# A Hough transform layer and a wavelet block on eight cores: the second projection in three parts

**Profiler page.** The page is one execution under the profiler, slowest core; times in us unless marked ns, Lnnn a source line. Parts: engine busy times, 40 slices in busy tenths (PEclk is TensorE's granted clock), DMA queues, the critical chain, the costliest instruction groups (busy, mean ns, idle before and its releaser), DMA issues.

```text
span 112.3 us, 2668 instructions; the slowest of 8 cores (111.1 to 112.3 us)
## 1 busy us (share of the span) xinstructions
PE 97.0 (86%) x1094; PEld 67.4 (60%) x1094; DVE 66.7 (59%) x159; ACT 51.2 (46%) x96; POOL 21.6 (19%) x60
## 2 busy tenths in 40 slices
PE   6953998998999999999989999999996999896600
PEld 4310257994859979954479997577622248784400
DVE  0014259996957925856599901974049997634780
ACT  0004058835264105556599403970067995832300
POOL 7700000000230000059600191002005921000000
PEclk9999999999999999999999999999999999999996
DMA  0998999999999999994079999940000000000023
GB/s 15 118 307 250 296 325 308 317 340 311 310 316 337 298 292 334 334 338 181 19 219 225 302 277 314 353 199 6 0 6 0 0 0 0 0 0 0 6 99 100
DMA packets 6655, 20.90 MB, mean 186 GB/s; under 512 B 1128, under 2 KB 1520, under 8 KB 6384
## 3 DMA queue, kind: packets, MB, share of 16 engines
q1 hardware_dynamic: 6064, 17.45, 49.9%
q0 software_dynamic: 432, 3.12, 9.1%
q10 hardware_dynamic: 144, 0.13, 0.3%
HBM read 20.17 MB, written 0.52 MB: 184 GB/s over the span
## 4 chain that ended last, share of the span: by engine, by line
PE 63%; DVE 18%; DMA 8%; ACT 4%; issue 3%; SPq 1%; DVEq 0%
PE psum L665 13%; PE psum L749 12%; PE psum L653 11%; PE psum L607 9%; DVE X L1345 8%; DMA X<-x 8%; PE psum L576 6%; PE psum L834 2%; PE psum L618 1%; PE psum L630 1%; DVE mix L396 1%; PE psum L593 1%; DVE rT L1200 1%; DVE vst L1353 1%; PE psum L852 1%
## 5 line engine op out<-in xcount | busy, mean ns | idle before, releaser
L653 PE MATMUL psum<-ht,w_rho_r 128*128 128x360 f32 (+1 forms) x72 | 13.4, 337 | 0.5 <-ACT ht L942 0.5
L653 PEld LDWEIGHTS psum<-ht,w_rho_r 128*128 128x128 f32 x72 | 11.9, 188 | 2.7 <-issue 1.4
L749 PE MATMUL psum<-tiles,zT 128*128 128x288 f32 (+9 forms) x84 | 12.9, 314 | 0.4 <-ACT zT L942 0.4
L749 PEld LDWEIGHTS psum<-tiles,zT 128*128 128x128 f32 x84 | 12.0, 189 | 2.0 <-ACT zT L942 1.3
L607 PE MATMUL psum<-ring,rT 128*128 128x160 f32 (+7 forms) x96 | 11.9, 278 | 0.2 <-ACT rT L942 0.2
L607 PEld LDWEIGHTS psum<-ring,rT 128*128 128x128 f32 x96 | 11.1, 191 | 0.5 <-ACT rT L942 0.4
L576 PE MATMUL psum<-X,wto 128*32 128x512 f32 x32 | 8.4, 597 | 3.3 <-DMA X<-x 3.3
L665 PE MATMUL psum<-pad_i,w 32*32 32x512 f32 x288 | 10.3, 596 | 0.0
L665 PE MATMUL psum<-pad,w 32*32 32x512 f32 x288 | 10.3, 598 | 0.0
L1067 ACT ACTIVATE devs<-X,small 128x1024 f32<-128x1024 f32 (+1 forms) x8 | 8.3, 1042 | 1.6 <-DVE small L1350 1.2
L1345 DVE SCALAR_TENSOR_TENSOR X<-psum,vec,X 128x1024 f32<-128x1024 f32 (+1 forms) x8 | 8.7, 1147 | 0.4 <-PE psum L790 0.4
(11 more groups left out here) (183 smaller groups left out, 155.5 us busy)
## 6 DMA issues: line engine op xcount, KB each, us to landing
X<-x SPq DMA_DIRECT2D x7, 512.0 KB, 14.6
early_piece<-rest SPq DMA_DIRECT2D x4, 512.0 KB, 14.4
piece_raw<-rest SPq DMA_DIRECT2D x4, 512.0 KB, 13.0
piece_votes<-rest SPq DMA_DIRECT2D x4, 512.0 KB, 8.1
piece_z<-rest SPq DMA_DIRECT2D x3, 512.0 KB, 10.4
tiles<-votet POOLq DMA_DIRECT2D x1, 1084.0 KB, 13.3
tiles<-votet POOLq DMA_DIRECT2D x1, 1082.0 KB, 19.0
tiles<-votet POOLq DMA_DIRECT2D x1, 880.0 KB, 10.4
```

The costliest lines, as they stand in the source:

```text
L653: mm = nc.tensor.matmul(o[:, :, c0:c0 + CSEG + pads], w_rho_r[:, wl, s, :], ht4[:, hl, b, :, CZ - CSEG - pads:CZ], start=(first and s == 0 ...
L749: return nc.tensor.matmul(bank[NR * g + r][:, :].rearrange("p (y x) -> p y x", x=WW)[:, y0:y1, x0:x1], zT[:, g, c, l, w, :, :].rearrange(" ...
```

**Starting point.**

| | before |
|---|---|
| median of 3 runs | 114.87 us |
| the profiled execution: its own time / span of its slowest core | 114.14 us / 112.3 us |
| TensorE matmuls busy | 97.0 us (86% of the span), 1094 instructions |
| TensorE weight loads busy | 67.4 us |
| VectorE / ScalarE / GpSimd busy | 66.7 / 51.2 / 21.6 us |
| one matmul instruction of the projection (L576), mean | 597 ns |
| share of the chain that ended last | TensorE 63%, VectorE 18%, DMA 8%, ScalarE 4% |
| granted clock of TensorE, eight cores | 0.967 to 0.992 |
| spans of the eight cores | 111.1 to 112.3 us |

**Task.**

```python
y = conv1x1(x, W_to, b_to)                     # 128 -> 32 channels ("projection")
total = jnp.maximum(vote.sum(axis=0), 1.0)
ht = jnp.einsum('bcp,pq->bcq', relu(y).reshape(B, 32, P), vote) / total   # Hough sums
z = conv over the 89 rho rows of ht, 9 taps, 32 -> 32 channels            # "rho conv"
z = relu(batchnorm(z, gamma_f, beta_f))        # statistics over all 8 images
iht = jnp.einsum('bcq,pq->bcp', relu(z)..., vote) / 32                    # back
h2 = conv 3x3 of concat([y, iht]) + b_cat
out = batchnorm(x + conv1x1(h2, W_from, b_from))
# then a second layer: Haar transform, gates, projection, inverse transform, + identity
```

**Change tried.** The projection of the second four images is issued in three parts. Image 0 of the group goes ahead of `spread(0)`, image 1 behind it, and images 2 and 3 stay where the whole was. It writes banks 0 and 1, those of the first two chunks of the Hough sums, in place of 4 and 5, and so it waits for two `ht_norm` in place of two `ht4_lo`. The filler ahead of `spread(0)` is gone, with its wait. `rho_conv(1)` writes bank 2 in place of 0, and the second group's Hough sums wait in addition until the projection's banks are copied (`y_sb`). The readers of the projection's banks take the group's pair.

```diff
-WARM_START, WARM_SPREAD, WARM_V, WARM_NORM = 4, 2, 3, 6
+WARM_START, WARM_V, WARM_NORM = 4, 3, 6
...
-Y_BANKS, RT_BANKS = (4, 5), (6, 7)
+Y_BANKS, RT_BANKS = ((4, 5), (0, 1)), (6, 7)
 HOUGH_BANKS, TOTAL_BANKS, SPREAD_BANKS = (0, 1, 2), (3, 6, 7), (4, 5, 6, 7)
-Z_BANKS = (3, 0, 3, 3, 0, 1, 2, 3)
+Z_BANKS = (3, 2, 3, 3, 0, 1, 2, 3)
...
             def project_in(g, order):
                 if g:
 
-                    pe.wait_ge(sem("ht4_lo"), 2)
+                    pe.wait_ge(sem("ht_norm"), 2)
                 for j, h in order:
...
-                    mm = nc.tensor.matmul(bank[Y_BANKS[h]][CW * j:CW * j + CW, :], wto[:, :],
+                    mm = nc.tensor.matmul(bank[Y_BANKS[g][h]][CW * j:CW * j + CW, :], wto[:, :],
                                           X[:, J * g + j, 512 * h:512 * h + 512], start=True, stop=True,
                                           tile_position=(0, CW * j))
...
                 hough(0, c, 1)
-            pe.wait_ge(sem("ht_norm"), 1)
-            warm_ones(WARM_SPREAD, TOTAL_BANKS[0])
+
+            project_in(1, [(0, h) for h in range(2)])
             spread(0)
+            project_in(1, [(1, h) for h in range(2)])
             rho_conv(0)
             rho_conv(1)
-            project_in(1, [(j, h) for h in range(2) for j in range(J)])
+            project_in(1, [(j, h) for h in range(2) for j in range(2, J)])
             rho_conv(2, terms=((0, 0), (1, 0)))
             transposes_r(1)
             rho_conv(2, terms=((0, 1),))
             pe.wait_ge(sem("z_sb"), 2)
+            pe.wait_ge(sem("y_sb"), 4)
             for c in range(NCH):
                 hough(1, c, 0)
                 hough(1, c, 1)
```

More of the change, by code:

```diff
@@ L677, in _ @@
             pe.wait_ge(sem("ident_ok"), 1)
-            warm_ones = lambda n, o: keep_clock(n, bank[o][:, 0:256], ones[:, :], ones[:, 0:1].to_broadcast([128, 256]))
             transposes_r(0, (0,))
@@ L953, in to_pad @@
                 nc.scalar.activation(pad[:, g, 1 + 16 * h:17 + 16 * h, 1:1 + WW],
-                                     bank[Y_BANKS[h]][:, :].rearrange("p (r c) -> p r c", c=WW), **how).then_inc(sem(done), 1)
+                                     bank[Y_BANKS[g][h]][:, :].rearrange("p (r c) -> p r c", c=WW), **how).then_inc(sem(done), 1)
             def iht_to_pad(i, done, banks=0):
@@ L1193, in relu_y @@
                 V.tensor_scalar(r_sb[:, 512 * h:512 * h + 512].rearrange("p (q r c) -> p r q c", q=NC, r=BR),
-                                bank[Y_BANKS[h]][:, :].rearrange("p (r q c) -> p r q c", q=NC, c=BC), vec[:, V_BTO:V_BTO + 1], 0.0,
+                                bank[Y_BANKS[g][h]][:, :].rearrange("p (r q c) -> p r q c", q=NC, c=BC), vec[:, V_BTO:V_BTO + 1], 0.0,
                                 ALU.add, ALU.max).then_inc(sem("r_done"), 1)
```

**Effect.** The kernel now needs 1.4% more time.

The changed kernel takes 116.49 us (median of 10 runs, 115.89 to 117.82), the kernel before 114.75 us in the same comparison (median of 10, 114.35 to 116.82). The ratio is 1.0139, 95% interval 1.0103 to 1.0175: slower by 1.2 to 2.0 us. A few executions of a kernel run some per cent longer than the rest; the medians hold all executions, the ratios leave those out, so a ratio is not quite the quotient of two medians.

The account below looks back on a forecast made before the run. TensorE was taken to bound the stretch: part one 1.75 less 0.87 hidden, part two 1.75 less 0.54, part three 0, at most 2.1 us; less 0.3 for overlap, on 114.87, gave 116.7 us, range 115.7 to 117.5.

Parts of the forecast that it names:

- the step that missed: Where one projection part meets work on other columns, some overlap was estimated to take 0.3 us off the added 2.1.
- the two holes: TensorE around the first spread: 0.87 us of filler ahead, 0.54 us wait behind; parts there add about 0.9 and 1.2.
- an image projected alone holds TensorE as long as four: Second group's projection: one image's four matmuls share 32 columns, go one after the other, and cost about 1.75 us.
- The rival that the prediction named: Projection matmuls of one image 0.12 us apart: two parts fit the holes, third halves, about 113.9 us; no separate chance.
- TensorE is the bound, so all of it counts: Last Hough sums through rho convolutions: time added to TensorE's stream should reach the end; time filling a hole is free.
- The last two images cost what all four did: Part three, at the old place: about the 1.75 us that the whole projection takes now, so 0 added.
- the 1.75 of the prediction: Time that one image projected alone was said to hold the array, in us, as much as four images.
- The sum without the overlap: Added time of all three projection parts before the 0.3 us is taken off: 2.1 us at most.
- No new wait on a bank: Projection's new banks: no wait should show, as VectorE and ScalarE finish with them before copying the transposes.

**Why the prediction came out right, and the step that missed.**

The prediction was 116.7 us, between 115.7 and 117.5; measured were 116.49 us against 114.75 before, ratio 1.0139 (1.0103 to 1.0175), and in a second comparison 116.3 us, ratio 1.0190 (1.0158 to 1.0222). The kernel got slower because the projection, cut in three, holds TensorE three times as long: each part takes about as long as the whole did, and the two holes hide only a part of the two that were added. Below, "the stretch" is the time from the end of the first group's last Hough sum to the start of the second group's first, on the median of eight cores.

- **The main cause: an image projected alone holds TensorE as long as four.** The prediction read this from two rows of the trace before: sixteen matmuls of four images in 1.92 us, four matmuls of one image in 1.88 us. In the changed kernel the parts of four, four and eight matmuls take 1.91, 1.90 and 1.91 us. Three blocks of 1.9 us stand where there was one. The clean proof is a run with two images in place of one behind the spread, and nothing ahead of it: the stretch is 10.97 us for 10.96 us. And with the same number of matmuls at the same places, but two images side by side, a part takes 1.05 us and the kernel 0.6% more than before in place of 1.4 to 1.9%. The rival that the prediction named, matmuls of one image 0.12 us apart, did not come about: they start 0.43 us apart. The Trainium skill, TensorEngine Tiling (Array Packing), section Key Properties, says that different tiles of the array can load and multiply in parallel. The traces agree for images in different columns: a round takes 0.43 us whether it holds one, two or four of them. Matmuls on the same 32 columns went one after the other in every part.
- **TensorE is the bound, so all of it counts.** Right. The stretch takes 12.03 us in place of 9.76, +2.27, and the stages behind keep their length (22.15 us to the back transform in both). The repeated comparison gives 2.2 us in the time, the first one 1.6 us (1.2 to 2.0); why that one lies under the 2.27 us is open.
- **The two holes hide 0.87 us (the filler ahead of the spread) and 0.54 us (the wait behind it).** Right in kind. Only the part ahead of the spread lengthened the stretch by 1.03 us and the kernel by 0.7% (0.5 to 1.0); only a part behind the spread by 1.20 us and 1.1% (0.4 to 1.7). The prediction had 0.9 and 1.2. The first hole is smaller than the filler that stood in it: with the filler the spread started 0.80 us behind the last Hough sum, and without filler or part TensorE idled 0.75 us there.
- **The last two images cost what all four did.** Right: 1.84 us for 1.85.
- **The step that missed: "some overlap ... takes off an estimated 0.3".** There is none. A part comes out at 1.83 us from its start to the start of what follows, longer than the four rounds of 0.43 (1.72) and than the 1.75 of the prediction. So each boundary adds about 0.1 us and takes nothing off. The sum without the overlap was 2.1 us; measured are 2.27 in the trace: 1.83 for 0.80 up to the spread, 2.65 for 1.40 from there to the rho convolution, and 0 behind. With its 0.3 taken off the prediction added 1.8 us, and it lay so close to 116.49 by luck: the first comparison came out low, and the wrong term went the same way. The Trainium skill, TensorEngine Tiling (Array Packing), section Key Properties, also says that a change of tiling mode drains TensorE. The spread (tiles of 32x32) has its first weight load 0.84 us behind the end of the projection's last one (tiles of 128x32), where inside a part the gap is 0.32 us, which fits that; no run here kept the mode across that boundary, so the drain by itself isn't shown.
- **No new wait on a bank.** Right. With the whole projection back at its old place, but with the new banks, the added wait and no filler, the ratio to the kernel before is 0.9992 (0.9967 to 1.0018).

**What to carry to other kernels.**

A matmul that fills only a part of the array is cheap because of its neighbours in the other columns. Before you move one of a packed set into a hole, count rounds (the steps of 0.43 us here, in which all column groups work side by side), not instructions: the piece that leaves saves nothing until its whole round is empty, and it pays full length where it lands. A hole of 0.75 us can't take four steps of 0.43.

Such a set could be split along its long dimension, here the pixels, with all column groups together in each part, so that rounds really leave the old place. No run tried it. With the images of this kernel it could not be had at these places, because the last of the four lands too late. In the kernel before, GpSimd waits for that image until 30.04 us, while the spread starts at 25.66 us and the rho convolution at 27.06 us:

```profile
30.04 1.95 POOL L524 DMA_DIRECT2D tiles<-votet  x3 [24.59 <-DMA X<-x]
```

So check by the trace that all inputs of a part have landed by then. Two images side by side in the hole ahead of the spread already waited for the second one on most cores, and that made the stretch up to 11.71 us long, where a core that did not wait had 10.34.

**What the runs showed of the hardware that was not expected.**

The last four products (L879 before, L880 after: eight instructions of 128x256) take 1.99 us on many cores, and longer on some in every one of the kernels, up to 3.68 us. On the slowest core of the changed kernel the granted clock is 1.00 of full speed from 96 to 105 us and 0.54 on the mean from 105.1 to 108.8 us, close to half, the lower of its two levels (1.2 GHz of 2.4). The chain of that core has them at 3.69 us:

```profile
105.06 0.04 issue
105.11 3.69 PE psum L880 x8
108.80 0.02 issue
108.82 0.48 ACT bands L1097
```

The row of its page for the granted clock falls at the same place, in the last slices:

```profile
PEclk9999999999999999999999999999999999999587
```

In the executions that were profiled, three of eight cores had more than 3.2 us here with the change and one of eight before. In the 1.95 us ahead of it TensorE had been busy for 1.02 us, in short bursts among waits for the gates, at a granted clock of 1.00. A core that ran the products in 1.99 us shows the same bursts before them, so what decides it is open. That it hits other cores in each execution, for up to 1.7 us, is one reason why single spans of these kernels can't be compared to better than a microsecond, and why the stretch was compared over eight cores. Another is the time at which the stretch begins: on the eight cores of the kernel before, the last Hough sum ends between 23.3 and 24.9 us.
